# Down-projection blocks of both token halves put in one sequence in a transformer-layer kernel

### Which function is being tuned?

```
x = res + ctx @ Wo.T                       # attention, 8 heads, 1 key/value head
res = x
h = ada_rms(x, time_emb, ln2_w, ln2_tw)    # RMS norm with a gain that depends on the sequence
mlp = silu(h @ Wg.T) * (h @ Wu.T) @ Wd.T
return res + mlp
```

### What was edited?

On PE, the loop over halves and tiles becomes one sequence of 16 tiles, with `down` always two tiles behind gate and up, across the border of the halves too. On DVE, the first half's additions to the residual come after the second half's second `activate` in place of after the first half's last. No arithmetic is altered.

```diff
@@ PE
-            for h in range(2):
-                for i in range(IT):
-                    if h == 1 or i >= 3:
-                        gate_up(h, i)
-                    if i >= 2:
-                        down(h, i - 2, IT if h == 0 else IT - 2)
-                    if h == 0 and i == 5:
-                        sum_squares_cut()
-                if h == 0:
-                    down(h, IT - 2)
-                    down(h, IT - 1)
-                else:
-                    last_downs(h)
+            for n in range(2, 2 * IT):
+                if n >= 3:
+                    gate_up(n // IT, n % IT)
+                h, i = (n - 2) // IT, (n - 2) % IT
+                down(h, i, IT if h == 0 else IT - 2)
+                if n == 5:
+                    sum_squares_cut()
+            last_downs(1)
@@ DVE, in the loop over h and i behind activate(h, i)
-                if h == 0:
-                    residual2()
+                    if h == 1 and i == 1:
+                        residual2()
```

### What did one profiled run look like?

The page is one execution under the profiler, slowest core; times in us unless marked ns, Lnnn a source line. Parts: engine busy times, 40 slices in busy tenths (PEclk is TensorE's granted clock), DMA queues, the critical chain, the costliest instruction groups (busy, mean ns, idle before and its releaser), DMA issues.

```text
span 121.3 us, 2246 instructions
## 1 busy us (share of the span) xinstructions
PE 115.2 (95%) x830; PEld 89.3 (74%) x830; DVE 76.4 (63%) x158; ACT 58.6 (48%) x114; POOL 48.8 (40%) x69
## 2 busy tenths in 40 slices
PE   6968999999999999999999999999999999999991
PEld 6845686877777655888888888866888888888880
DVE  2869776878985649399910794776366453255282
ACT  4594666787787878994041368830111101101100
POOL 1026579696776781999999800000000000000000
PEclk9999999999999999999999999999999999999999
DMA  2899991000000000000000000000400000000004
GB/s 59 233 295 373 393 382 52 3 0 5 3 5 0 5 0 3 0 0 5 0 0 0 0 0 0 0 0 5 173 0 0 0 0 0 0 3 0 0 0 173
DMA packets 5210, 6.58 MB, mean 54 GB/s; under 512 B 720, under 2 KB 3152, under 8 KB 5200
## 3 DMA queue, kind: packets, MB, share of 16 engines
q1 hardware_dynamic: 5056, 6.44, 15.6%
q10 hardware_dynamic: 144, 0.00, 0.1%
HBM read 5.40 MB, written 1.05 MB: 53 GB/s over the span
## 4 chain that ended last, share of the span: by engine, by line
PE 83%; DMA 5%; DVE 3%; SPq 3%; issue 2%; ACT 1%; POOL 0%
PE r_banks L234 12%; PE r_banks L235 12%; PE r_banks L236 12%; PE x_bank L234 7%; PE x_bank L236 7%; PE x_bank L235 6%; DMA tw_s<-in_tw 5%; PE r_banks L316 4%; PE x_bank L357 3%; PE y_bank L299 2%; PE r_banks L331 2%; PE x_bank L288 2%; PE v_bank L357 2%; PE y_bank L323 1%; SPq L211 1%
## 5 line engine op out<-in xcount | busy, mean ns | idle before, releaser
L786 DVE TENSOR_TENSOR act<-r_banks,gate 128x512 f32<-128x512 f32 x16 | 11.0, 688 | 24.6 <-PE r_banks L236 21.8
L603 ACT ACTIVATE gate<-r_banks 128x512 f32<-128x512 f32 x16 | 9.3, 595 | 30.9 <-PE r_banks L236 24.3
L234 PE MATMUL r_banks<-h_h,w_h 128*128 128x512 f32 x60 | 23.8, 396 | 0.0
L235 PE MATMUL r_banks<-h_l,w_h 128*128 128x512 f32 x60 | 23.7, 395 | 0.0
L236 PE MATMUL r_banks<-h_h,w_l 128*128 128x512 f32 x60 | 23.6, 394 | 0.0
L902 POOL TENSOR_TENSOR w_l<-w_s,w_h 128x512 fp32r<-128x512 f32 x12 | 16.5, 1398 | 2.6 <-DVE h_l L777 2.6
L790 DVE TENSOR_TENSOR act_l<-act,act_h 128x512 fp32r<-128x512 f32 x16 | 13.5, 841 | 0.5
L236 PEld LDWEIGHTS r_banks<-h_h,w_l 128*128 128x128 f32 x60 | 11.3, 188 | 2.8
L234 PEld LDWEIGHTS r_banks<-h_h,w_h 128*128 128x128 f32 x60 | 11.3, 188 | 2.7
L235 PEld LDWEIGHTS r_banks<-h_l,w_h 128*128 128x128 f32 x60 | 11.3, 188 | 2.7
L750 DVE TENSOR_REDUCE top<-r_banks 128x4 f32<-128x512 f32 (+1 forms) x15 | 10.2, 721 | 2.8 <-issue 1.5
(11 more groups left out here) (162 smaller groups left out, 216.9 us busy)
## 6 DMA issues: line engine op xcount, KB each, us to landing
w_s<-in_weights SPq DMA_DIRECT2D x13, 256.0 KB, 6.8
x<-in_x_t SPq DMA_DIRECT2D x3, 256.0 KB, 6.1
out_t<-x SPq DMA_DIRECT2D x3, 256.0 KB, 2.0
tw_s<-in_tw SPq DMA_DIRECT2D x2, 256.0 KB, 4.5
wqkv_s<-in_wqkv SPq DMA_DIRECT2D x1, 320.0 KB, 4.7
x<-in_x_t SPq DMA_DIRECT2D x2, 128.0 KB, 2.6
out_t<-x SPq DMA_DIRECT2D x2, 128.0 KB, 1.8
ident<-in_consts SPq DMA_DIRECT2D x1, 64.0 KB, 4.9
```

The source lines that it names most:

```text
L234: pe.matmul(dst, wh, xh, start=first, stop=False)
L235: pe.matmul(dst, wh, xl, start=False, stop=False)
L603: nc.scalar.activation(gate[:, n % 2, :], r_banks[:, n % 2, :], ACT.Silu).then_inc(g_free, 1)
L786: ve.tensor_tensor(act[:, n % 2, :], r_banks[:, 2 + n % 2, :], gate[:, n % 2, :], ALU.mult).then_inc(u_free, 1)
```

### How fast was the old version?

| what | value |
|---|---|
| median of 3 runs | 123.51 us (123.43 to 123.67) |
| the profiled execution, its own time | 123.25 us |
| its span in the trace | 121.3 us |
| PE busy | 115.2 us (95% of the span) |
| DVE busy | 76.4 us (63%) |
| ACT busy | 58.6 us (48%) |
| share of the chain that ended last | PE 83%, DMA 5%, DVE 3% |
| granted PE clock, by slices of the span | 9 tenths or more in all 40 |

### Did it help?

The kernel now needs 1.0% less time.

| | before | after |
|---|---|---|
| median time | 123.43 us (122.81 to 123.67, 5 runs) | 122.21 us (121.80 to 122.33, 5 runs) |
| span of the profiled execution | 121.3 us | 120.1 us |
| PE busy | 115.2 us (95%) | 114.8 us (96%) |

The ratio is 0.9898 with a 95% interval of 0.9864 to 0.9931: faster by 1.0%, clear of the noise, and in the direction forecast. Two things are to be explained: the gain, and the 0.3 us beyond the 0.93 us forecast.

The account below looks back on a forecast made before the run. PE was taken to bound the kernel, with 0.94 us of waits and restarts at the border on its chain. Taking 0.93 us off 123.51 gave 122.58 us, range 122.35 to 122.85.

Parts of the forecast that it names:

- 0.93 us forecast: Whole kernel: predicted saving, 122.58 us against 123.51; chance 0.95 for faster by over 0.2%.
- the loss of two waits at the border of the token halves: PE, end of first half: two adjacent down blocks wait for act_l; waits and slow restarts cost 0.94 us, all saved.
- The second point of the prediction: DVE, second half's start: first half's additions end near 91.5 us, PE needs them near 92.35; about 0.85 us left.
- The strongest way to end slower: DVE misses the additions' deadline by 1.2 us or more with restart: about 123.8 us; chance 0.02 for slower.
- the last one of the sum: Whole kernel: 0.93 us taken off 123.51 gives 122.58 us, with matmul and DVE operation counts unchanged.

### Why the prediction had the gain right and the time too high

The main cause of the measured outcome is the loss of two waits at the border of the token halves: 0.92 us of the 1.22 us gained. Before, the first half's last two down blocks came directly after one another on PE, and each waited for its own `act_l` (the low part of the activation, made by DVE). From the last matmul ahead of them (80.92 us) to the first of the second half (84.89 us) the trace shows 3.97 us, where thirteen steps at the pitch of 0.233 us make 3.03. In the changed kernel no such gap is left, and from the MLP's first matmul to the last it takes 70.67 and 70.66 us in two traces, against 71.59 and 71.58 before: 0.92 us less, where the prediction had counted 0.94. That this is the waits, and not the new order, is shown by a kernel that kept the old order and only summed the squares of the second half's norm 1.4 us earlier: both waits vanish, and the same stretch takes 70.66 us. With both edits at once it takes 70.67 us, so they remove the same thing. The prediction had this mechanism right.

Why the waits were there can be read from the trace of the kernel before. ACT first made the second half's norm and only then the silu of the last two tiles. Its timeline ahead of the border:

```profile
72.96 0.69 ACT L589 ACTIVATE rstd<-y_bank,eps 128x512 f32<-128x512 f32 x1 [1.37 <-PE y_bank L381]
73.67 1.28 ACT L591 ACT_TABLE_LOAD   x1
74.97 0.64 ACT L591 ACTIVATE rstd<-rstd 128x512 f32<-128x512 f32 x1
76.36 1.24 ACT L509 ACTIVATE h_h<-h 128x512 fp32r<-128x512 f32 x2 [0.76 <-DVE h L772]
77.61 1.28 ACT L603 ACT_TABLE_LOAD   x1
78.91 1.08 ACT L603 ACTIVATE gate<-r_banks 128x512 f32<-128x512 f32 x2
```

ACT waits 1.37 us for the squares, then the two table loads and the norm hold the silu to 78.91 us, and DVE, which needs it, makes its last two activations late. With the squares summed earlier ACT does not wait for them, and the silu comes 1.37 us sooner (77.39 us in that kernel's trace, which runs 0.15 us ahead); with the new order PE has a gate and up to do in that time. The Trainium skill, in "Perfetto Trace Analysis", section Optimization Strategy, says to look for the gaps on the engine that binds, to find the semaphore and the instruction that ends each, and to make that dependency start sooner or finish faster; this case's traces agree: with the squares summed sooner, the 0.94 us read from the gap came back as 0.93 us (71.59 to 70.66).

The second point of the prediction, that the first half's additions would meet their new deadline, the second half's first down block, with about 0.85 us to spare, held: 0.93 us. (Its own terms, up's end at 88.3 us, 1.87 us of activation and 1.39 us of additions, make 91.56 us against 92.35, so 0.79.) The strongest way to end slower, that DVE misses the deadline, did not come about. The place of the additions does matter a little: put back ahead of the second half's activations, with the new order of down blocks kept, they hold DVE until the first bank of the last down block is done, PE loses 0.23 us in the stretch, and the kernel took 122.71 us, where the changed kernel beside it took 122.14.

The step that failed is the last one of the sum: 123.51 - 0.93 = 122.58 us takes the border off the whole time and puts every other change at nothing. A part of the whole time lies beyond the span of the trace, and that part did not stay as it was. On one chip, 20 executions of the kernel before and 8 of the changed one have mean times 1.23 us apart. Of this, 0.87 us lies in the span, near the 0.93 us forecast; the other 0.37 us (both rounded) lies beyond it: 2.18 us before, 1.81 us after. The base had a smaller share in the miss. The prediction took 123.51 us, the median of three executions; five, those three among them, stood beside the changed kernel and gave 123.43 us. So the 0.37 us by which the forecast is too high is 0.08 us of base and 0.29 us of gain beyond the 0.93. The range, about a quarter of a microsecond to either side, had no room for the two together.

What stays open is why less time lies beyond the span. It went with the place of the additions: with these in their old place, in three kernels on that chip, 19 of 36 executions had more than 2.0 us there; with these behind the second half's second activation, in two kernels, none of 19 had. With the new order of down blocks kept and the additions alone put back, 5 of 10 had, so the order of the down blocks by itself does not take it away. That is a link seen afterwards and not a cause shown: no trace is of one of the long executions. By the ratios alone the excess would not even be certain, since a gain of 0.92 us would be 0.9925 and both intervals of the changed kernel (0.9864 to 0.9931, 0.9857 to 0.9933) hold that.

### What carries over to other kernels?

Where PE runs at its pitch but for one gap, read the gap by the starts of the matmuls and take off the plain steps in it: here that gave 0.94 us, and the stretch became 0.92 us shorter. The wait that the profile names (0.3 us) is only a part of it. Check the deadline that the new order sets for others, by the first signal that lets them start and not by the end of the block. A range must also hold the scatter of the reference: here the median of one unaltered kernel moved by 0.48 us between sets of runs on two chips. And where a time moves by more than its trace does, compare time and span execution by execution, to see on which side of the trace's ends the rest lies.

### What did the runs show of the hardware that was not expected?

The two waits on PE cost more than the idle time that the profile gives them. The view of waits names 0.30 us, that of the first block; the starts at the second block of the kernel before are these:

```profile
82.87 0.39 PE L236 MATMUL x_bank<-act_h,w_l 128*128 128x512 f32 x1
83.41 0.47 PE L234 MATMUL x_bank<-act_h,w_h 128*128 128x512 f32 x1
83.72 0.40 PE L235 MATMUL x_bank<-act_l,w_h 128*128 128x512 f32 x1
```

The starts were 0.70 and 0.54 us apart at the two blocks' first matmuls, and 0.32 and 0.31 us at the next ones, against a pitch of 0.233 us: 0.47 + 0.31 + 0.09 + 0.08 = 0.95 us. A part of each gap does not show as idle because the matmul ahead of it is still under way (0.39 to 0.40 us long at a pitch of 0.233). The first matmul after a wait is also longer in the trace, 0.47 to 0.48 us.

Between the logarithm and the exponential of the second half's norm ACT loaded a table again (1.28 us at 73.67 us, on the chain that made the waits). The Trainium skill, in "ScalarE: Activation LUTs", section What ACT_TABLE_LOAD costs, gives about 1,283 ns for the load, which the trace bears out, and another 1,380 ns of draining with every switch to a different set, which it does not: from the logarithm's end at 73.65 us to the exponential's start at 74.97 us pass 1.32 us in all. In the attention stage of the same execution, where the kernel itself had loaded one table set ahead (L623, `preload_act_table_set(EXP_TABLE)`), the same pair of instructions runs with no load between:

```profile
43.49 0.69 ACT L589 ACTIVATE rstd<-x_bank,eps 128x512 f32<-128x512 f32 x1 [0.68 <-PE x_bank L372]
44.21 0.63 ACT L591 ACTIVATE rstd<-rstd 128x512 f32<-128x512 f32 x1
```

Whether the kernel gains without the load at 73.67 us was not tried.
